# Token mixing and quantised FFN on eight cores: product order, chunk 0's weight casts and the token transpose changed

### What does this kernel compute?

```python
xn = layernorm(x)
xx = shift(xn, 1 token)                       # zero ahead of the first token
xk, xv, xr = (xn * m + xx * (1 - m) for m in (time_mix_k, time_mix_v, time_mix_r))
k, v, r = xk @ Wk.T, xv @ Wv.T, xr @ Wr.T     # Wk, Wv, Wr: 1024 x 1024
s = (sigmoid(r) * wkv(decay, first, k, v)) @ Wo.T   # wkv: a scan over the tokens of a sequence
Wq = lambda W: clip(round(W / scale), -128, 127) * scale   # scale = max|W| / 127
h = gelu(xn @ Wq(W_fc).T + b_fc + 2 * (xn @ A_fc.T) @ B_fc.T)      # 4096 wide
f = h @ Wq(W_proj).T + b_proj + 2 * (h @ A_proj.T) @ B_proj.T
y = x + s * silu(f)                           # x: 16 x 4096 x 1024, f32
```

### Which lines change?

In a channel block the four fc products now come before k and v, and ScalarE's gelu before the scan's work. The staging of W_fc no longer shares its time with the casts of W_r, W_k and W_v: in chunk 0 the slabs of these are cast from f32 straight into the ring, and the bf16 copies for later chunks are written beside them. Chunk 0's tokens are turned, and mixed for r, between the roundings of W_proj. From chunk 1 on 32 transposing transfers of 128x128 on SyncE's queue replace TensorE's transposes and ScalarE's copies. The second pair of token tiles is fetched after two stages, not eight.

```diff
 # TensorE
                 for i in range(NCH):
                     middle(i)
                     receive(i)
                     for db in range(8):
+                        expand(i, db)
                         key_value(i, db)
-                        expand(i, db)
-                    ahead = i + 1 < NCH
                     project(i, 0)
-                    if ahead:
-                        turn(i + 1, 0)
                     middle2(i)
-                    if ahead:
-                        turn(i + 1, 1)
                     project(i, 1)
...
 # ScalarE, per block: gelu of fc(db), and then inverse(db - 1), deviation, terms(db)
-                        if db > 0:
-                            inverse(i, db - 1)
-                        if ahead and db % 4 == 0:
-                            deviation(i + 1, db // 4)
-                        terms(i, db)
                         for fb in range(4 * db, 4 * db + 4):
...
+                        if db > 0:
+                            inverse(i, db - 1)
+                        if ahead and db % 4 == 0:
+                            deviation(i + 1, db // 4)
+                        terms(i, db)
 # ScalarE, rounding
+                        if m == 1 and j == 5:
+                            e.wait_ge(v_qd, XN_FREE)
+                            for tb in range(4):
+                                turned(tb)
 # VectorE, rounding
+                        if m == 1 and j == 7:
+                            e.wait_ge(v_qd, MIX_FREE)
+                            previous(0)
+                        if m == 1 and j >= 8:
+                            mix_receive(j - 8)
                 e.wait_ge(v_qd, ALL_STAGED)
-                previous(0)
                 for cb in range(CB):
-                    mix(0, cb)
+                    mix_key_value(cb)
 # VectorE, mix of chunks 1 and up
+                    e.wait_ge(q_T[cb], 64 * c)
 # GpSimd
-                for src, dst, done in ((w_wr, wr_s, q_cr), (w_wk, wk_s, q_ck),
-                                       (w_wv, wv_s, q_cv)):
-                    for b in range(8):
-                        e.dma_start(out=dst[b * 128:(b + 1) * 128, :],
-                                    in_=src[b * 128:(b + 1) * 128, :]).then_inc(done, 16)
...
+                e.wait_ge(v_qd, RING_FREE)
+                for db in range(8):
+                    cast_slab(slab_r(0, db), w_wr, db)
                 e.wait_ge(v_qd, ALL_STAGED)
...
+                for db in range(8):
+                    cast_slab(slab_k(0, db), w_wk, db)
+                    cast_slab(slab_v(0, db), w_wv, db)
+                    e.dma_start(out=wo[:, db * 1024:(db + 1) * 1024],
+                                in_=w_wo[db * 128:(db + 1) * 128, :]).then_inc(q_wo, 16)
+                    cast_rows(wr_s, w_wr, db, q_cr)
+                    cast_rows(wk_s, w_wk, db, q_ck)
+                    cast_rows(wv_s, w_wv, db, q_cv)
 # SyncE
+                def turn(c):
+                    e.wait_ge(pe_fc, 8 * c)
+                    e.wait_ge(v_pv, c + 1)
+                    e.wait_ge(v_xn, 4 * c + 4)
+                    for cb in range(CB):
+                        for tb in range(4):
+                            o = tb * 1024 + cb * 128
+                            e.dma_start_transpose(
+                                out=xn_ct[:, cb * XW + 16 + tb * 128:
+                                          cb * XW + 16 + (tb + 1) * 128],
+                                in_=xnn[:, o:o + 128]).then_inc(q_T[cb], 16)
...
-                for s in range(8):
-                    stage(w_wfc, s)
+                stage(w_wfc, 0)
+                stage(w_wfc, 1)
                 fetch_x(0, 2)
                 fetch_x(0, 3)
+                for s in range(2, 8):
+                    stage(w_wfc, s)
...
                     if i + 1 < NCH:
                         for db in range(8):
                             fetch_slab(slab_r(i + 1, db), wr_s, db)
+                        turn(i + 1)
                     for g in range(8):
                         store(8 * i + g)
```

More of the change, by code:

```diff
@@ L23 @@
 ROWS = 2 * 4096
-XW = TC + 2
+XW = TC + 16
 NSLAB = 56
@@ L55, in slab_r, with slab_fc, is_cast, landed @@
     return NSLAB * i + db
+def slab_fc(i, fb):
+    return NSLAB * i + 8 + 6 * (fb // 4) + fb % 4
 def slab_k(i, db):
-    return NSLAB * i + 8 + 6 * db
+    return NSLAB * i + 8 + 6 * db + 4
 def slab_v(i, db):
-    return NSLAB * i + 8 + 6 * db + 1
-def slab_fc(i, fb):
-    return NSLAB * i + 8 + 6 * (fb // 4) + 2 + fb % 4
+    return NSLAB * i + 8 + 6 * db + 5
+def is_cast(n):
+    return n < 8 or (n < NSLAB and (n - 8) % 6 >= 4)
+def landed(n):
+    return 16 * sum(1 for m in range(n % RING, n + 1, RING) if is_cast(m) == is_cast(n))
 def build_nc():
@@ L121, in build_nc @@
         car = sb("car", [128, 24])
+        bfc = sb("bfc", [128, C], BF16)
         with nc.sbuf_tensor("stg", [128, 32 * 1024], F32) as staged:
             stg = staged
-        h = sb("h", [128, FB * 512], BF16)
-        wo = sb("wo", [128, CB * 1024], BF16)
+        ring = sb("ring", [128, RING * 1024], BF16)
         xn_ct = sb("xn_ct", [128, CB * XW], BF16)
@@ L130, in build_nc @@
         xv = sb("xv", [128, CB * 512], BF16)
-        ring = sb("ring", [128, RING * 1024], BF16)
+        num = sb("num", [128, 512])
+        den = sb("den", [128, 512])
+        h = sb("h", [128, FB * 512], BF16)
+        wo = sb("wo", [128, CB * 1024], BF16)
         xres = sb("xres", [128, 3 * 512])
@@ L135, in build_nc @@
         ext = sb("ext", [128, 3 * 513])
-        num = sb("num", [128, 512])
-        den = sb("den", [128, 512])
-        bfc = sb("bfc", [128, C], BF16)
         bpj = sb("bpj", [128, C], BF16)
@@ L167, in build_nc @@
         v_st = sem("v_st"); v_ag = sem("v_ag"); v_xn = sem("v_xn")
-        v_pv = sem("v_pv"); v_d = sem("v_d")
+        v_pv = sem("v_pv"); v_d = sem("v_d"); v_d0 = sem("v_d0")
         v_mr = sem("v_mr"); v_mk = sem("v_mk"); v_mv = sem("v_mv")
@@ L178, in build_nc @@
         q_B = sem("q_B"); q_hml = sem("q_hml"); q_wo = sem("q_wo")
+        q_T = [sem(f"q_T{cb}") for cb in range(CB)]
         q_ck = sem("q_ck"); q_cv = sem("q_cv"); q_cr = sem("q_cr"); q_fs = sem("q_fs")
@@ L182, in build_nc @@
         q_sl = [sem(f"q_sl{s}") for s in range(RING)]
+        q_cs = [sem(f"q_cs{s}") for s in range(RING)]
         q_xr = [sem(f"q_xr{s}") for s in range(3)]
@@ L186, in build_nc @@
         N_SMALL = 5
+        RING_FREE = 16 + 2
+        XN_FREE = 16 + 4
+        MIX_FREE = 16 + 7
         ALL_STAGED = 32
@@ L221, in slab, with turn @@
                 def slab(n):
-                    e.wait_ge(q_sl[n % RING], 16 * (n // RING + 1))
+                    e.wait_ge((q_cs if is_cast(n) else q_sl)[n % RING], landed(n))
                     return slot(n)
-                def turn(c, tb):
-                    e.wait_ge(v_xn, 4 * c + tb + 1)
+                def turn(tb):
+                    e.wait_ge(v_xn, tb + 1)
                     if tb >= 2:
-                        e.wait_ge(a_T, 4 * c + tb - 1)
-                    elif c > 0:
-                        e.wait_ge(v_e1, 8 * (c - 1) + 7 + tb)
+                        e.wait_ge(a_T, tb - 1)
                     for cb in range(CB):
@@ L246, in middle @@
                     p = open_a(use_mid(i))
-                    e.wait_ge(a_T, 4 * (i + 1))
                     for cb in range(CB):
-                        o = cb * XW + 2
+                        if i == 0 and cb == 0:
+                            e.wait_ge(a_T, 4)
+                        if i > 0:
+                            e.wait_ge(q_T[cb], 64 * i)
+                        o = cb * XW + 16
                         t = e.matmul(p, afc[:, cb * 128:(cb + 1) * 128],
@@ L262, in key_value @@
                         e.wait_ge(v_mv, 8 * (i + 1))
-                    if db >= 2:
+                    if db >= 2 or i > 0:
                         e.wait_ge(v_e1, 8 * i + db - 1)
@@ L283, in expand @@
                         e.wait_ge(a_A, use_mid(i) + 1)
-                        if i == 0:
-                            e.wait_ge(q_B, 16 * 8)
                     for j in range(4):
@@ L341, in _ @@
                 for tb in range(2):
-                    turn(0, tb)
+                    turn(tb)
                 for m in range(2):
@@ L351, in _ @@
                 for tb in range(2, 4):
-                    turn(0, tb)
-                e.wait_ge(q_a, 32)
+                    turn(tb)
+                e.wait_ge(q_a, 16 * 6)
                 for i in range(NCH):
@@ L370, in _ @@
                     output(i, 0)
-                    if ahead:
-                        turn(i + 1, 2)
                     output(i, 1)
-                    if ahead:
-                        turn(i + 1, 3)
                     for g in range(2, 8):
@@ L406, in normalise @@
                     e.wait_ge(v_ag, m + 1)
-                    if c > 0:
+                    if c == 1:
                         e.wait_ge(pe_T, m - 3)
```

(107 more changed lines are left out.)

### What does the profiler show before the change?

How to read it: one execution, slowest core, us unless ns; L and a number is a source line. 1 busy time by engine, 2 the same in 40 slices (tenths; PEclk the granted TensorE clock), 3 DMA queues, 4 the chain that set the end, 5 groups by cost and what they waited for, 6 DMA issues and landing times.

```text
span 3255.5 us, 43001 instructions; the slowest of 8 cores (3247.8 to 3255.5 us)
## 1 busy us (share of the span) xinstructions
PE 2869.1 (88%) x14086; PEld 1279.5 (39%) x14086; DVE 1965.6 (60%) x2783; ACT 1481.9 (46%) x1906; POOL 37.4 (1%) x57
## 2 busy tenths in 40 slices
PE   0000899999999999999999999999999999999999
PEld 0000344444444444444444444444444444444444
DVE  0456765758475665748485665748485665757481
ACT  0034553627163544627272644627272644537271
POOL 1001100000000000000000000000000000000000
PEclk9999999999999999999999999999999999999999
DMA  9583533435152534335251534434251524334241
GB/s 140 178 245 116 159 95 118 124 95 162 62 164 73 149 97 126 117 95 155 69 169 62 155 91 130 116 98 149 75 173 57 154 90 136 111 101 130 85 123 43
DMA packets 191133, 389.64 MB, mean 120 GB/s; under 512 B 21058, under 2 KB 21187, under 8 KB 190532
## 3 DMA queue, kind: packets, MB, share of 16 engines
q1 hardware_dynamic: 188356, 377.71, 38.5%
q0 software_dynamic: 2560, 9.18, 2.2%
HBM read 354.03 MB, written 48.23 MB: 124 GB/s over the span
## 4 chain that ended last, share of the span: by engine, by line
PE 68%; DVE 15%; issue 6%; SPq 5%; ACT 3%; DMA 2%; DVEq 1%; ACTq 0%
PE PA L300 28%; PE PA L279 14%; PE PA L241 7%; PE PV L336 7%; PE PK L241 4%; PE PV L241 4%; SPq L793 4%; DVE ext L465 3%; DVE ext L492 2%; ACT stg L667 1%; DVE pm L540 1%; DVE den L487 1%; DVE xr L475 1%; DVE xr L489 1%; DVE num L505 1%
## 5 line engine op out<-in xcount | busy, mean ns | idle before, releaser
L300 PE MATMUL PA<-wpj,h 128*128 128x512 bf16 x4096 | 936.4, 388 | 53.0 <-ACT h L700 53.0
L279 PE MATMUL PA<-xn_ct,ring 128*128 128x512 bf16 x4096 | 910.0, 379 | 2.3 <-ACT h L700 2.3
L300 PEld LDWEIGHTS PA<-wpj,h 128*128 128x128 bf16 x4096 | 406.0, 100 | 553.7 <-issue 99.6
L279 PEld LDWEIGHTS PA<-xn_ct,ring 128*128 128x128 bf16 x4096 | 398.7, 98 | 493.2 <-issue 7.0
L520 DVE TENSOR_TENSOR gt<-gt,PV 128x512 f32<-128x512 f32 x128 | 88.0, 688 | 624.2 <-PE PV L336 373.6
L655 ACT ACTIVATE gt<-PA,scl 128x512 f32<-128x512 f32 x128 | 86.3, 687 | 754.2 <-PE PA L309 754.0
L700 ACT ACTIVATE h<-PA,vec,scl 128x512 bf16<-128x512 f32 x512 | 356.7, 777 | 1.6
L465 DVE TENSOR_TENSOR_SCAN ext<-vw,ext,PK 128x512 f32<-128x512 f32 x128 | 164.0, 1281 | 202.8 <-PE PK L241 185.7
L241 PE MATMUL PA<-xr,ring 128*128 128x512 bf16 x1024 | 226.4, 382 | 24.4 <-DVE xr L437 24.4
L241 PE MATMUL PK<-xk,ring 128*128 128x512 bf16 x1024 | 243.1, 380 | 0.0
L241 PE MATMUL PV<-xv,ring 128*128 128x512 bf16 x1024 | 241.9, 379 | 0.0
(11 more groups left out here) (84 smaller groups left out, 2456.6 us busy)
## 6 DMA issues: line engine op xcount, KB each, us to landing
ring<-wfc_s SPq DMA_DIRECT2D x512, 256.0 KB, 2.8
xld<-xd SPq DMA_DIRECT2D x64, 512.0 KB, 5.3
ring<-wr_s SPq DMA_DIRECT2D x128, 256.0 KB, 2.9
xres<-xd SPq DMA_DIRECT2D x128, 256.0 KB, 2.7
ring<-wk_s SPq DMA_DIRECT2D x128, 256.0 KB, 2.8
ring<-wv_s SPq DMA_DIRECT2D x128, 256.0 KB, 2.7
y<-xres SPq DMA_DIRECT2D x128, 256.0 KB, 2.0
stg<-w_wfc SPq DMA_DIRECT2D x8, 2048.0 KB, 45.8
```

Source lines behind the costliest of these rows:

```text
L279: t = e.matmul(p, w[:, cb * 128:(cb + 1) * 128], xn_ct[:, o:o + 512], start=(cb == 0), stop=False)
L300: e.matmul(p, h[:, fb * 512 + tb * 128:fb * 512 + (tb + 1) * 128], wpj[:, o:o + 512], start=(fb == 0), stop=False)
```

### How long did it take before?

| what | value |
|---|---|
| time, median of 3 | 3258.36 us |
| profiled execution: time, span of its slowest core | 3257.08 us, 3255.5 us |
| busy: PE, DVE, ACT | 2869.1, 1965.6, 1481.9 us |
| PE waits at L300 (projection) for the last gelu (L700), 16 times | 53.0 us |
| last rounding of W_proj done; first product of r in chunk 0 starts | 303.8 us; 335.91 us |
| DMA from HBM to `xres`: issue on SyncE, median from issue to landing | 0.33 us, 2.7 us |

### What was expected?

It took transfers in the start stage and TensorE in the chunks as the bounds. Terms -115 + 35 - 80 - 28 + 15 = -173 us gave 3085 us, range 3010 to 3180.

### What happened to the run time?

New time over old: 0.9454, so faster.

The kernel after takes 3079.98 us (median of 4, 3076.07 to 3082.21) against 3258.24 us before: ratio 0.9454, 95% interval 0.9435 to 0.9472, so 178 us less.

The account below looks back on a forecast made before the run.

Parts of the forecast that it names:

- step on the start stage: Before r's first product: without the casts and last reduction, first maximum 93 us earlier, near 75; r starts 115 us earlier.
- step on chunk 0: In chunk 0: k and v slabs sit behind GpSimd's bias work and share a queue with postponed casts; 35 us paid back.
- Order in a channel block: At the projection in 16 chunks: with k and v behind fc, wait and slow first tile vanish, 16 x 5 = 80 us.
- Turns off TensorE: In 15 chunks: four turns of 0.45 us leave TensorE, 15 x 1.9 = 28 us less.
- The feared case: In 15 chunks: 32 transposing transfers serialize at 2.7 us, 86 us; 30 us lost per chunk, 3535 us; slower given 0.10.
- The scan ends later: In each chunk: scan ends 7 us later, may cost 1 us ahead of the output product, 15 us in all.
- The second stage: In the start stage, after the first maximum: it should keep its 99 us.
- Work between the roundings: In the start stage: turning and mixing for r add some 11 us there, remove most of 32 us before the first product.

### Why was the prediction right, and where its terms were not?

The forecast was 3085 us (3010 to 3180), and 3080 was measured. Most terms came out. The step on the start stage named only half of a cause, and the step on chunk 0 put the wait at the wrong slabs.

**The main cause is two gains of about equal size: a start stage 111 us shorter, of which chunk 0 gave 32 back, and 15 later chunks that are 6.5 us shorter each, 98 us in all.** Of the parts, the order of the products is worth most: with k and v put back ahead of fc (and the scan ahead of the gelu) the kernel took 3155.7 us instead of 3080, and 180.1 us in a chunk instead of 175.6.

**Order in a channel block (forecast -80 us: the wait at the projection and its slow first tile vanish; 76 measured by the medians): right.** The projection's first tile takes the PSUM bank of the second gelu of the last four. Before, TensorE waited there 3.3 us in a chunk (53.0 us in 16). Behind fc, k and v give it 3.5 us of work while ScalarE loads its table (1.28 us) and does two gelu (1.46 us). The wait fell to 8.5 us in all. That ScalarE's order alone doesn't do it was shown by changing it alone, with k and v still first: the wait stayed at 48.5 us and the kernel took 3187 us. TensorE's order is needed; whether it is enough without ScalarE's was not tried.

The other part is the clock. Before, around one such wait (busy, granted clock, DMA share, GB/s by stretch):

```profile
1527.00:1533.70 6.70, 6.70 (x34) 1.00 0.57 167
1533.80:1537.50 3.70, 0.03 (x4) 0.84 0.30 99
1537.50:1543.00 5.50, 5.47 (x13) 0.50 0.00 0
1543.00:1547.00 4.00, 4.00 (x20) 0.98 0.00 0
```

After a pause of 3.70 us TensorE ran 5.5 us at 0.50 of its clock, the level of 1.2 GHz: 13 products in a stretch in which 25 fit at the full one. In the kernel after, the stretches around the same place have 1.00:

```profile
1416.00:1420.50 4.50, 4.50 (x23) 1.00 1.01 281
1420.90:1426.00 5.10, 5.10 (x24) 1.00 0.96 253
```

The Trainium skill (TensorE: Matmul & The Clock Gate, What's actually happening) has the granted clock follow how busy the engine has been; these rows agree.

**Turns off TensorE (forecast -28 us, 22 measured): right in kind, a little too large.** With only the turns back on TensorE the kernel took 3100 us, 1.5 us more in a chunk where the four turns are 1.9. Where the other 0.4 us went was not followed.

**The transposing transfers do not make it slower.** The feared case was 2.7 us for each of 32, one after another, 86 us in a chunk. SyncE's queue needs 41.19 us for 32, and the next chunk's r comes 33 us after their end. TensorE has no wait for them. From 475 us on, in chunk 1, to the end, these are all of its waits:

```profile
PE PA L316 <- ACT h L741: 8.5, 14, 1.2
PE PA L297 <- ACT h L741: 1.0, 2, 0.8
```

Their cost shows elsewhere: stores and loads of `xres` stand behind them, and VectorE waits 142.6 us for `xres`, 14 times, which TensorE never feels. In the kernel before, and with the turns put back on TensorE, VectorE has no such wait. The Trainium skill (VectorE: DVE Perf Modes, The three transpose paths) gives 1309 ns for one 128x128 transpose in bf16; the trace has a median of 1.234 us of queue for each, which is near it, and a landing 2.4 us after the issue, which is not.

**The scan ends later (forecast +15 us, measured nothing).** In the whole run the output product waited 0.1 us. The projection's first two tiles and the product between them, 16 us, are room enough for the last block's scan.

**Start stage (forecast -115 us, measured -111): right in size, wrong in its cause.** The forecast put the whole of the earlier first maximum (the largest magnitude of W_fc), 168.5 to 76.7 us, down to the absent casts. It passed over the order of the token fetch. VectorE takes the statistics of the token tiles ahead of the eight reductions, which are 34.7 us in a row; before, the second pair of tiles landed last of all:

```profile
128.30 1.28 DVE L391 BATCH_NORM_STATS2 st<-xld 128x6 f32<-128x512 f32 x2 [76.90 <-DMA xld<-xd]
...
133.70 34.69 DVE L540 TENSOR_REDUCE pm<-stg 128x1 f32<-128x4096 f32 x8
```

With only that pair fetched late again the maximum came at 108.7 us and the kernel took 3108.7 us; with only the casts put back it came at 130.9 us and the kernel took 3093.4 us. So the 92 us needed both: less to transfer, and a VectorE that works on each stage as it lands. That the forecast's 93 us fit is luck in part: by its own cause, the casts alone, they would have been 60. The second stage kept its length, 99 us before and 102 after.

**Chunk 0 pays back (forecast +35 us, measured +32): right in size and in the casts, wrong in the slabs.** The forecast had the slabs of k and v come late, behind GpSimd's bias work; TensorE waited 0.8 us for them, and 29.9 us for slabs of fc. The postponed casts fill 71% of the transfer engines there, and the fc slabs land after 15.5 us; with the casts put back into the start stage they landed after 5.0 us, and the chunk took 178 us instead of 216.5. Postponing the casts gains 52 us up to the first product of r and loses 39 in chunk 0.

**Work between the roundings (in the forecast 11 us added there, and most of 32 us taken away behind them, 22 net): right up to the first product, worth less in the end.** From the second maximum to the first product of r it took 68.1 us before and 45.9 us after, 22.2 less. With chunk 0's tokens turned and mixed for r behind the roundings again it took 58.6 us, so this move is 12.7 us of it. The end came 6 us later by the ratio, not clear of the interval, and chunk 1 started 6.6 us later in the mean of four cores: chunk 0 took the rest, a third of it as longer waits for fc slabs, and the remainder was not followed.

The five parts put back one at a time sum to 31 + 18 + 76 + 22 + 6 = 153 of the 178 us. Parts that work together, as the token fetch and the casts do, need not add up. The rest was not tried; the mix of chunk 0 split into one part for r and a later one for k and v is a piece of the change that no run put back.

### What carries over to other kernels?

Ahead of a product that needs the bank of the last activation, put products that need nothing from it: the gain is the wait and, where the pause lowers the clock, the slow products after it as well. When transfers are postponed, charge them to the stage that they land in, and look there whether later gains ahead of it survive. An engine's queue is part of a transfer's price: a pair of token tiles fetched last held up 34.7 us of reductions, which then waited for no data of their own.

### What did the runs show of the hardware?

After a pause of 3.70 us TensorE ran 5.5 us at half clock, some 2.8 us lost on top of the wait. Over 16 chunks the projection waited 53.0 us and was busy 31.3 us longer than in the kernel after. A transposing transfer of 128x128 bf16 took 1.23 us of SyncE's queue for 32 KB, where a plain transfer of 256 KB took 0.33 us in the kernel before: bytes alone did not tell the queue's time. The loads issued behind 32 of them came so late that VectorE waited 142.6 us for them. A 256 KB slab landed after 15.5 us beside casting transfers that held 71.1% of the transfer engines, and after 5.0 us in the same chunk without these casts.
